# Sixteen copies of x in DRAM, one transfer for each wide load, weights laid out by partition

## The chip, the cores and the metric

The kernel runs on the 8 cores of one Trainium2 chip. Each core takes 256 of the 2048 rows of the batch, and the cores don't talk to each other. The metric is the device time in microseconds of the slowest core. The median of three runs before the change was 437.69 us (437.14 to 439.51).

## The reference, cut to what matters

39 embedding tables are looked up for each row of the batch (16 numbers each), which gives e, 39 fields by 16. A compressed interaction network of three layers follows, then a small tower:

```python
for i, S in enumerate([128, 128, 128]):
    Wr = Ws[i].reshape(39, Fk, S)                  # Fk = 39, 64, 64
    out = relu(einsum('bfd,bgd,fgs->bsd', x, h, Wr) + bs[i][None, :, None])
    h, direct = (out[:, :64], out[:, 64:])         # the last layer: direct = out
result = concatenate(directs, axis=1).sum(axis=-1)
y = relu(relu(concat([result, dense_ctx]) @ W_top1 + b_top1) @ W_top2 + b_top2) @ W_top3
```

So each layer needs, for each row and each of the 16 numbers, all products x[f] * h[g], and a matrix over the pairs (f, g). Layer 0 has x with itself, layers 1 and 2 have x with 64 fields of h.

## The kernel before, in words

**Tiles.** The 256 rows of a core go through in nine tiles: 16 rows, seven times 32, and 16 rows. A tile has 16 numbers for each row, so a full tile has 512 columns. A column is one (row, number); the 39 fields lie on partitions or on chunks.

**Chunks.** In layers 1 and 2, h lies on the partitions twice (64 + 64). A chunk is one product of VectorE: 128 partitions by 512 columns, where partitions 0 to 63 hold one field of x, repeated 64 times, and partitions 64 to 127 another. There are 20 chunks (WIDE_CHUNKS), one of them for field 38 alone. Layer 0 takes 7 chunks of 117 partitions: three groups of 39 fields, each beside the fields that follow at some distance, so it needs x with its first 20 rows repeated behind the 39 (WRAP).

**Where x comes from.** GpSimd gathers the embedding rows into SBUF (L391). SyncE stores them to x_rows in DRAM (store_fields, L433), field by field, 39 rows and the 20 wrapped ones; three transfers for each full tile. From x_rows SyncE then loads x_base (L442), x_pairs (L448), and x_wide (load_wide, L453 and L458). x_wide is the large one: for each chunk, two fields repeated over 64 partitions each. A half of a tile's wide load is 10 chunks; it goes out as one transfer to partitions 0 to 63 and one to 64 to 127, and the first half has one more over 128 partitions for field 38 (L453). Each reads one stretch of x_rows 64 times (a step of 0).

**What is stored where.** x_wide has three slots of half a tile (WIDE_RING). So tile j+1's first half may come when layer 2 of tile j-1 has been multiplied, and tile j's second half when the first half of layer 2 of tile j-1 has. x_base and x_pairs have one slot each. GpSimd's gathers run three tiles ahead (AHEAD).

**The order on SyncE** is written out by hand (L468 to L532). At the start: ids, then W0 and its mirrored copy, W1, the first part of W2, the biases, and after these store_fields(0), the rest of W2, and tile 0's loads; tile 0's wide load is cut in four parts (FIRST_WIDE). Then, for each tile j (L509): wait until layer 0 of tile j has been multiplied (wait_z_made), wait until the rows of tile j+1 have landed in DRAM (wait_stored), load base and pairs of j+1, the second half of j, the first half of j+1, and store the rows of tile j+2.

**The other engines.** VectorE multiplies (L590) in the order layer 1 of j, layer 0 of j+1, layer 2 of j. ScalarE rounds the products for the split matmuls (L783), GpSimd subtracts for the low parts (L376) between its gathers, and TensorE contracts (L660, L676 with split operands, L687 with whole ones). At the start ScalarE rounds the weights (weight_hi, L817), after it has waited for VectorE's addition of W0 and its mirror (L541).

Of the kernel before, what the change touches and what calls it, by code (L numbers as in the profile page):

```python
# [24 lines left out]
F32 = mybir.dt.float32  # L25
# [9 lines left out]
P = 128  # L35
HALF = 64
# [20 lines left out]

PAIRED = FIELDS // 2
WIDE_CHUNKS = PAIRED + 1


HALF_CHUNKS = WIDE_CHUNKS // 2
# [90 lines left out]
W2_FIRST = units(2)[W2_FIRST_UNITS[-1]][2]  # L153
# [63 lines left out]
def store_parts(j):  # L217

    n = GATHER_FIELDS[j]
    parts = [(0, 0, FIELDS // n, n), (FIELDS // n * n, FIELDS // n, 1, FIELDS % n),  # L220
             (FIELDS, 0, WRAP // n, n), (FIELDS + WRAP // n * n, WRAP // n, 1, WRAP % n)]
    return sorted((part for part in parts if part[3]), key=lambda part: part[1] + part[2])


def in_slot(j, counts):
# [2 lines left out]


LATER_GATHERS = [0] + GATHERS[1:]  # L230
STORES = [len(store_parts(j)) for j in range(TILES)]


def build(nc, t):
    with ExitStack() as ctx:
# [3 lines left out]
        def sem(name):  # L239
            return ctx.enter_context(nc.semaphore(name))  # L240
# [63 lines left out]
        w2_rest_loaded = sem("w2_rest_loaded")  # L304
# [4 lines left out]
        biases_loaded = sem("biases_loaded")  # L309
        base_loaded = sem("x_base_loaded")  # L310
        first_pairs_loaded = sem("first_pairs_loaded")
        pairs_loaded = sem("x_pairs_loaded")
# [66 lines left out]
        def wait_weights(eng, layers):  # L379

            for l in layers:
                eng.wait_ge(w_full_made[l], len(units(l)) - len(split_units(l)))
                eng.wait_ge(w_lo_made[l], len(split_units(l)))

        @block.gpsimd
        def _(pool):
            def gather(j, groups):

                for g in groups:
                    column = FIRST_GATHER[j] + g  # L390
                    pool.indirect_dma_start(  # L391
                        out=rows[:, j % AHEAD, g * DIM:(g + 1) * DIM], out_offset=None, in_=t["tables"],
                        in_offset=bass.IndirectOffsetOnAxis(ap=table_row[:, column:column + 1].bitcast(U32), axis=0),
                    ).then_inc(gathered[j % AHEAD] if j else first_gathered[g], 16)


            pool.wait_ge(ids_loaded, 16)
            nc.gpsimd.tensor_tensor(table_row[:, :], ids_and_starts[:, 0, :], ids_and_starts[:, 1, :], ALU.add
                                    ).then_inc(table_rows_made, 1)
            pool.wait_ge(table_rows_made, 1)  # L400
            for j in range(AHEAD):
                gather(j, range(GATHERS[j]))
            if EARLY_LO:
                pool.wait_ge(lo_made["pool"], EARLY_LO)

            for j in range(TILES):
                los = [(l, u) for l, u in ORDER if kind_of(l, u) == "pool" and not (l == 0 and j == LAST)]
                if j + AHEAD < TILES:
                    pool.wait_ge(x_stored[j % AHEAD], 16 * in_slot(j, STORES))
                for i, (layer, u) in enumerate(los):  # L410
                    if not lo_on_vector(j + (layer == 0), layer, u):
                        make_lo(pool, j + (layer == 0), layer, u)
                    if j + AHEAD < TILES:
                        gather(j + AHEAD, gathers_at(j + AHEAD, i))

        @block.sync
        def _(sp):
            def dram(j, row, pattern):

                return bass.AP(x_rows.tensor, X_ROWS * DIM * FIRST_ROW[j] + row * COLS[j], pattern)  # L420

            def store_fields(j):


                if j:
                    sp.wait_ge(gathered[j % AHEAD], 16 * in_slot(j, LATER_GATHERS))
                for row, g, gathers, fields in store_parts(j):
                    if j == 0:
                        for i in range(g, g + gathers):
                            sp.wait_ge(first_gathered[i], 16)  # L430
                    n = fields * TILE_ROWS[j]
                    src = rows[0:n, j % AHEAD, g * DIM:(g + gathers) * DIM].rearrange("p (f d) -> p f d", d=DIM)
                    sp.dma_start(dram(j, row, [[DIM, n], [GATHER_FIELDS[j] * COLS[j], gathers], [1, DIM]]), src  # L433
                                 ).then_inc(x_stored[j % AHEAD], 16)

            def window(j, row, lead, c0, c1):

# [32 lines left out]
            sp.wait_ge(pad_zero, 1)  # L470
            sp.dma_start(w_raw[0][0:PAIR_ROWS, :, :], t["W0"].rearrange("c r s -> r c s")).then_inc(w_loaded[0], 16)
            mirror = t["W0_mirror"].rearrange("c r s -> r c s")
            for g in range(1, PAIR_GROUPS):
                part = slice(g * FIELDS, (g + 1) * FIELDS)
                sp.dma_start(w0_mirror[part, 0, :], mirror[part, 0, :]).then_inc(w_loaded[0], 16)
            sp.dma_start(w0_mirror[0:PAIR_ROWS, 1:PAIR_CHUNKS, :],
                          mirror[:, 1:PAIR_CHUNKS, :]).then_inc(w_loaded[0], 16)

            def load_weights(layer, c0, c1):

                src = t[f"W{layer}"]
                if c0 == 0:
                    sp.dma_start(w_raw[layer][:, 0, :], bass.AP(src.tensor, (FIELDS - 1) * HALF * P,
                                                                [[0, 2], [P, HALF], [1, P]])).then_inc(w_loaded[layer], 16)
                    c0 = 1
                for half in range(2):
                    sp.dma_start(w_raw[layer][half * HALF:(half + 1) * HALF, c0:c1, :],  # L487
                                 bass.AP(src.tensor, (half * PAIRED + c0 - 1) * HALF * P,
                                         [[P, HALF], [HALF * P, c1 - c0], [1, P]])
                                 ).then_inc(w2_rest_loaded if c0 == W2_FIRST else w_loaded[layer], 16)  # L490

            load_weights(1, 0, WIDE_CHUNKS)
            load_weights(2, 0, W2_FIRST)
            for b, src in ((b0, t["b0"]), (b1, t["b1"]), (b2, t["b2"])):
                sp.dma_start(b[:, :], src.rearrange("(p o) -> p o", o=1)).then_inc(biases_loaded, 16)
# [39 lines left out]
        def _(dve):  # L535

            nc.vector.memset(w0_mirror[:, 0, :], 0.0).then_inc(pad_zero, 1)
            dve.wait_ge(w_loaded[0], 16 * 4)
# [229 lines left out]
        def _(act):  # L768
# [60 lines left out]
            def top2_relu(part):  # L829
                steps = TOP2 // P  # L830
                cols = TOP_PARTS[part]
                for m in range(steps):
                    act.wait_ge(top2_made, steps * part + m + 1)
                    nc.scalar.activation(act2[:, m, cols], top2_bank[m][:, cols], ACT.Relu,
                                         bias=bt2[:, m:m + 1]).then_inc(top2_out, 1)

            act.wait_ge(w0_added, 1)
            for u, _, _ in units(0):
                weight_hi(0, u)
            act.wait_ge(w_loaded[1], 16 * 3)  # L840
            for u, _, _ in units(1):
                weight_hi(1, u)
            act.wait_ge(w_loaded[2], 16 * 3)
# [6 lines left out]
            act.wait_ge(w2_rest_loaded, 16 * 2)  # L850
# [74 lines left out]
```

## Time and profile before

| what | value |
|---|---|
| median of three runs | 437.69 us |
| the profiled execution | 438.32 us |
| its span (core 1, the slowest) | 436.8 us |
| spans of all cores | 409.6 to 436.8 us |
| busy: TensorE matmul, VectorE, GpSimd, ScalarE | 77%, 64%, 59%, 42% |
| transfers issued by SyncE and ScalarE, share of 16 DMA engines | 70.3% |
| mean rate of all transfers | 146 GB/s |

The slices of the profile's page are the span in 40 equal parts of 10.9 us; a digit is the busy share in tenths, and 9 is 90% or more:

```profile
PE   0004573299769935999699989949997999989997
DVE  0220282376749807895879599929896899699430
PEclk9999557589689975999699999988999999999897
DMA  6814878997795999499969986997899489621000
GB/s 125 143 16 88 179 137 145 174 221 138 166 200 113 196 204 189 93 217 197 191 122 214 197 163 149 204 195 127 198 208 202 94 194 197 144 65 38 2 0 2
```

TensorE starts in the fourth slice, has gaps up to the sixteenth and shorter ones up to the 31st, and is nearly always busy in the last quarter. PEclk is the clock that TensorE was granted, in tenths. DMA is the mean busy share of the core's 16 DMA engines.

### The profile page before, as it was taken

Reading aid. Unit: us, or ns where it says so; the run is one execution under the profiler, and the core shown is the slowest. Engines: PE = TensorE matmul, PEld = TensorE weight load, DVE = VectorE, ACT = ScalarE, POOL = GpSimd, SP = SyncE. Lnnn points to the kernel's source line nnn. Section 1 sums busy time; section 2 is a strip of 40 time slices with the busy share of each in tenths; the row PEclk is TensorE's granted clock in tenths of the full one; section 3 lists DMA queues with packets and bytes.
Section 4 is the critical chain, followed back from the end, with each engine's and each line's share of the span. In section 5 each row is a group of like instructions: output and inputs, shape, how many; then the busy total and the mean of one; then the engine's idle time right before and its main releaser. Section 6 shows DMA issues by size and latency. Waiting matters only on the chain.

```text
span 436.8 us, 4805 instructions; the slowest of 8 cores (409.6 to 436.8 us)
## 1 busy us (share of the span) xinstructions
PE 334.7 (77%) x1183; PEld 224.3 (51%) x1183; DVE 281.1 (64%) x301; ACT 181.8 (42%) x260; POOL 259.2 (59%) x181
## 2 busy tenths in 40 slices
PE   0004573299769935999699989949997999989997
PEld 0002463165545613565466555626665666656896
DVE  0220282376749807895879599929896899699430
ACT  0320051154426503563455358404852556374332
POOL 5871023277738914797569789917775476566330
PEclk9999557589689975999699999988999999999897
DMA  6814878997795999499969986997899489621000
GB/s 125 143 16 88 179 137 145 174 221 138 166 200 113 196 204 189 93 217 197 191 122 214 197 163 149 204 195 127 198 208 202 94 194 197 144 65 38 2 0 2
DMA packets 36088, 63.85 MB, mean 146 GB/s; under 512 B 20390, under 2 KB 29536, under 8 KB 33322
## 3 DMA queue, kind: packets, MB, share of 16 engines
q1 hardware_dynamic: 33501, 62.88, 70.3%
q0 software_dynamic: 2560, 0.66, 2.6%
q8 instruction: 11, 0.18, 0.2%
q14 instruction: 16, 0.13, 0.1%
HBM read 62.56 MB, written 0.97 MB: 145 GB/s over the span
## 4 chain that ended last, share of the span: by engine, by line
DMA 39%; PE 31%; SPq 14%; DVE 6%; issue 6%; ACT 3%; POOL 1%; DVEq 0%; ACTq 0%; POOLq 0%
DMA x_wide<-x_rows 24%; DMA x_rows<-embedding_rows 15%; PE bank L687 11%; PE bank L676 10%; PE bank L660 6%; DVE z_pool L590 3%; SPq L458 3%; SPq L487 3%; SPq L448 2%; DVE z_full L590 2%; SPq L433 2%; PE bank L710 2%; ACT z_hi_pool L783 1%; PE bank L722 1%; SPq L430 1%
## 5 line engine op out<-in xcount | busy, mean ns | idle before, releaser
L376 POOL TENSOR_TENSOR z_lo_pool<-z_pool,z_hi_pool 128x1024 fp32r<-128x1024 f32 (+2 forms) x87 | 171.4, 1980 | 87.2 <-ACT z_hi_pool L783 71.5
L783 ACT ACTIVATE z_hi_pool<-z_pool 128x1024 fp32r<-128x1024 f32 (+4 forms) x98 | 83.4, 860 | 139.0 <-DVE z_pool L590 135.6
L687 PE MATMUL bank<-z_full,w_full 128*128 128x512 f32 (+4 forms) x318 | 133.8, 557 | 0.0
L590 DVE TENSOR_TENSOR z_pool<-x_wide,bank 128x1024 f32<-128x1024 f32 (+2 forms) x90 | 84.0, 950 | 56.3 <-DMA x_wide<-x_rows 42.6
L676 PE MATMUL bank<-z_hi_pool,w_hi 128*128 128x512 f32 (+3 forms) x160 | 75.0, 473 | 40.5 <-ACT z_hi_pool L783 40.5
L391 POOL DMA_INDIRECT embedding_rows<-in_tables,table_row x80 | 76.8, 960 | 41.5 <-DVE z_lo_pool L376 25.7
L687 PEld LDWEIGHTS bank<-z_full,w_full 128*128 128x128 f32 (+2 forms) x318 | 61.5, 196 | 46.6 <-issue 41.4
L590 DVE TENSOR_TENSOR z_full<-x_wide,bank 128x1536 f32<-128x1536 f32 (+5 forms) x45 | 70.5, 1566 | 3.9 <-PE bank L687 3.9
L676 PE MATMUL bank<-z_hi_pool,w_lo 128*128 128x512 f32 (+3 forms) x160 | 62.8, 396 | 0.0
L676 PEld LDWEIGHTS bank<-z_hi_pool,w_hi 128*128 128x128 f32 (+1 forms) x160 | 32.5, 203 | 57.3 <-issue 52.6
L660 PE MATMUL bank<-z_lo_pool,w_hi 128*128 128x512 f32 (+3 forms) x160 | 58.8, 440 | 0.0
L783 ACT ACTIVATE z_hi_own<-z_own 128x1024 fp32r<-128x1024 f32 (+4 forms) x53 | 42.8, 807 | 22.8 <-DVE z_own L590 20.1
L376 DVE TENSOR_TENSOR z_lo_own<-z_own,z_hi_own 128x1024 fp32r<-128x1024 f32 (+4 forms) x44 | 44.4, 1009 | 1.3 <-ACT z_hi_own L783 1.0
L590 DVE TENSOR_TENSOR z_own<-x_wide,bank 128x1024 f32<-128x1024 f32 (+2 forms) x45 | 41.0, 911 | 5.5 <-ACT bank L790 5.5
L676 PE MATMUL bank<-z_hi_own,w_hi 128*128 128x512 f32 (+3 forms) x79 | 31.8, 406 | 12.4 <-ACT z_hi_own L783 12.3
L660 PEld LDWEIGHTS bank<-z_lo_pool,w_hi 128*128 128x128 f32 (+1 forms) x160 | 30.8, 198 | 14.3 <-issue 10.2
L676 PEld LDWEIGHTS bank<-z_hi_pool,w_lo 128*128 128x128 f32 (+1 forms) x160 | 33.1, 207 | 9.2 <-issue 4.8
L790 ACT ACTIVATE bank<-bank,b 64x512 f32<-64x512 f32 (+1 forms) x36 | 21.7, 602 | 35.2 <-PE bank L660 23.1
L740 PE MATMUL bank<-z_pool 117*128 117x256 f32 x10 | 4.6, 647 | 34.6 <-issue 34.6
L676 PE MATMUL bank<-z_hi_own,w_lo 128*128 128x512 f32 (+3 forms) x79 | 31.1, 397 | 0.0
L590 DVE TENSOR_TENSOR z_full<-x_pairs,bank 117x1536 f32<-117x1536 f32 (+2 forms) x11 | 15.4, 1407 | 22.4 <-DMA x_pairs<-x_rows 22.4
L376 POOL TENSOR_TENSOR z_hi_pool<-z_pool,z_hi_pool 64x512 fp32r<-64x512 f32 (+1 forms) x9 | 10.4, 1152 | 31.5 <-ACT z_hi_pool L783 31.5
(49 smaller groups left out, 225.0 us busy)
## 6 DMA issues: line engine op xcount, KB each, us to landing
x_wide<-x_rows SPq DMA_DIRECT2D x14, 1280.0 KB
x_wide<-x_rows SPq DMA_DIRECT2D x14, 1152.0 KB
x_pairs<-x_rows SPq DMA_DIRECT2D x21, 390.0 KB
x_pairs<-x_rows SPq DMA_DIRECT2D x21, 156.0 KB
x_wide<-x_rows SPq DMA_DIRECT2D x2, 1216.0 KB
x_wide<-x_rows SPq DMA_DIRECT2D x9, 256.0 KB, 8.6
x_wide<-x_rows SPq DMA_DIRECT2D x6, 320.0 KB, 10.9
x_base<-x_rows SPq DMA_DIRECT2D x21, 78.0 KB
```

Of the source, the lines that this page charges most:

```text
L376: eng.tensor_tensor(lo[r], z_of(kind, n)[r, m, cols], hi[r].bitcast(F32), ALU.subtract).then_inc(lo_made[kind], 1)
L391: pool.indirect_dma_start(out=rows[:, j % AHEAD, g * DIM:(g + 1) * DIM], out_offset=None, in_=t["tables"], in_offset=bass.IndirectOffsetOn ...
L433: sp.dma_start(dram(j, row, [[DIM, n], [GATHER_FIELDS[j] * COLS[j], gathers], [1, DIM]]), src).then_inc(x_stored[j % AHEAD], 16)
L448: sp.dma_start(chunks_of(x_pairs, j, c0, c1)[g * FIELDS:(g + 1) * FIELDS], window(j, shift(0, g), [[COLS[j], FIELDS]], c0, c1)).then_inc(d ...
L458: sp.dma_start(wide_of(j, c0, c1)[half * HALF:(half + 1) * HALF], window(j, half * PAIRED - 1, [[0, HALF]], c0, c1)).then_inc(done, 16)
L487: sp.dma_start(w_raw[layer][half * HALF:(half + 1) * HALF, c0:c1, :], bass.AP(src.tensor, (half * PAIRED + c0 - 1) * HALF * P, [[P, HALF], ...
L590: nc.vector.tensor_tensor(out, fields, by, ALU.mult).then_inc(made[kind], 1)
L660: ins = nc.tensor.matmul(acc[:, cols], w_of[r, w, :], z[r, c - c0, :], start=False, stop=(final and c == c1 - 1))
L676: nc.tensor.matmul(acc[:, cols], part[layer][r, w, :], z_hi[kind][r, n % HI_RING[kind], c - c0, cols], start=(c == 0 and part is w_hi), st ...
L687: ins = nc.tensor.matmul(acc[:, cols], w_of, z_full[r, n % FULL_RING, c - c0, cols], start=(c == 0), stop=(final and c == c1 - 1))
L783: nc.scalar.activation(z_hi[kind][r, n % HI_RING[kind], m, 0:COLS[j]], z_of(kind, n)[r, m, 0:COLS[j]], ACT.Copy).then_inc(hi_made[kind], 1)
L790: nc.scalar.activation(out, acc[part, cols], ACT.Relu, bias=bias[part, :]).then_inc(done, 1)
```

## The change

Three things are changed.

- A second DRAM buffer, x_copies, holds for each tile 16 copies of a row of 20 chunks: the first eight have field 38 and fields 0 to 18, the last eight field 38 and fields 19 to 37. SyncE makes them by four DRAM to DRAM transfers a tile (copy_rows): one for the 20 wrapped rows of x_rows, two with 8 copies each, and one for field 38 with 16 copies. They stand right behind wait_stored(j+1), which moves ahead of wait_z_made(j, 0); the pair loads wait for all four. A half of a wide load is then one transfer to 128 partitions, with the source written as 16 rows read 8 times each. Tile 0 is loaded as before.
- The store has only the 39 rows (two transfers); the wrapped ones come by the copy. For tile 0, ScalarE stores the wrapped rows.
- W0, its mirror, W1 and W2 are laid out by partition on the host, so that each partition's weights are one stretch, and ScalarE issues their loads and the biases'. W2 is no longer loaded in two parts.

The core of the diff:

```diff
-    return sum(2 + i % 2 for i in range(1, n + 1) if i % WIDE_RING == n % WIDE_RING)
+    return sum(1 for i in range(1, n + 1) if i % WIDE_RING == n % WIDE_RING)
...
+        x_copies = nc.dram_tensor("x_copies", [TILES, COPIES, WIDE_CHUNKS * TILE], F32, kind="Internal").ap()
...
+            def copy_rows(j):
+
+                def copies(first, n, c0, chunks):
+                    return bass.AP(x_copies.tensor, (j * COPIES + first) * WIDE_CHUNKS * TILE + c0 * COLS[j],
+                                   [[WIDE_CHUNKS * TILE, n], [1, chunks * COLS[j]]])
+
+                sp.dma_start(dram(j, FIELDS, [[1, WRAP * COLS[j]]]),
+                             dram(j, 0, [[1, WRAP * COLS[j]]])).then_inc(x_copied, 16)
+                for half in range(2):
+                    sp.dma_start(copies(half * COPIES // 2, COPIES // 2, 1, PAIRED),
+                                 dram(j, half * PAIRED, [[0, COPIES // 2], [1, PAIRED * COLS[j]]])
+                                 ).then_inc(x_copied, 16)
+                sp.dma_start(copies(0, COPIES, 0, 1),
+                             dram(j, FIELDS - 1, [[0, COPIES], [1, COLS[j]]])).then_inc(x_copied, 16)
...
             def load_half(j, half):
                 c0, c1 = half * HALF_CHUNKS, WIDE_CHUNKS if half or j == LAST else HALF_CHUNKS
-                load_wide(j, c0, c1, wide_loaded[wide_place(j, c0) % WIDE_RING])
+                src = bass.AP(x_copies.tensor, j * COPIES * WIDE_CHUNKS * TILE + c0 * COLS[j],
+                              [[WIDE_CHUNKS * TILE, COPIES], [0, P // COPIES], [1, (c1 - c0) * COLS[j]]])
+                sp.dma_start(wide_of(j, c0, c1), src).then_inc(wide_loaded[wide_place(j, c0) % WIDE_RING], 16)
...
-            load_weights(1, 0, WIDE_CHUNKS)
-            load_weights(2, 0, W2_FIRST)
...
             store_fields(0)
-            load_weights(2, W2_FIRST, WIDE_CHUNKS)
             wait_stored(0)
...
             for j in range(LAST):
+                wait_stored(j + 1)
+                copy_rows(j + 1)
                 wait_z_made(sp, j, 0)
-                wait_stored(j + 1)
                 load_base(j + 1)
+                sp.wait_ge(x_copied, 16 * COPIES_A_TILE * (j + 1))
                 load_pairs(j + 1)
...
+            act.wait_ge(pad_zero, 1)
+            act.dma_start(w_raw[0][0:PAIR_ROWS, :, :], t["W0"].rearrange("r (c s) -> r c s", s=P)).then_inc(w_loaded[0], 16)
...
+            for l in (1, 2):
+                act.dma_start(w_raw[l][:, :, :], t[f"W{l}"].rearrange("r (c s) -> r c s", s=P)).then_inc(w_loaded[l], 16)
+            for b, src in ((b0, t["b0"]), (b1, t["b1"]), (b2, t["b2"])):
+                act.dma_start(b[:, :], src.rearrange("(p o) -> p o", o=1)).then_inc(biases_loaded, 16)
             act.wait_ge(w0_added, 1)
             for u, _, _ in units(0):
                 weight_hi(0, u)
+            for part in wrap_parts(0):
+                wait_first_gathers(act, part)
+                store_part(act, 0, part).then_inc(x_stored[0], 16)
```

## Rows read from the trace of the kernel before

**Rows 1.** The page's chain that ended last: shares by engine, then by line.

```profile
DMA 39%; PE 31%; SPq 14%; DVE 6%; issue 6%; ACT 3%; POOL 1%; DVEq 0%; ACTq 0%; POOLq 0%
DMA x_wide<-x_rows 24%; DMA x_rows<-embedding_rows 15%; PE bank L687 11%; PE bank L676 10%; PE bank L660 6%; DVE z_pool L590 3%; SPq L458 3%; SPq L487 3%; SPq L448 2%; DVE z_full L590 2%; SPq L433 2%; PE bank L710 2%; ACT z_hi_pool L783 1%; PE bank L722 1%; SPq L430 1%
```

**Rows 2.** The chain in order of time: start us, us, what.

```profile
74.89 35.02 DMA x_rows<-embedding_rows
...
143.11 23.39 DMA x_wide<-x_rows
166.66 1.23 DVE z_pool L590
...
313.62 18.86 DMA x_wide<-x_rows
332.64 1.23 DVE z_pool L590
```

**Rows 3.** Waits: engine, line, what it waited for: us in total, times, longest.

```profile
DVE z_pool L590 <- DMA x_wide<-x_rows: 42.6, 6, 15.2
SPq L466 <- DMA x_rows<-embedding_rows: 25.6, 8, 6.9
```

**Rows 4.** SyncE's queue at the start, in time: start us, us, what.

```profile
3.53 0.65 SPq L483 DMA_DIRECT2D x_wide<-in_W  x1
...
18.34 2.48 SPq L495 DMA_DIRECT2D b<-in_b  x3
22.82 13.93 SPq L433 DMA_DIRECT2D x_rows<-embedding_rows  x4
38.22 1.47 SPq L487 DMA_DIRECT2D x_wide<-in_W  x2
41.13 0.30 SPq L442 DMA_DIRECT2D x_base<-x_rows  x3
```

**Rows 5.** Timelines: a gather of GpSimd, an addition of VectorE, and core 5's SyncE.

```profile
9.64 0.94 POOL L391 DMA_INDIRECT embedding_rows<-in_tables,table_row  x1 [0.27 <-issue]
10.07 1.09 DVE L541 TENSOR_TENSOR z_pool<-z_pool 117x896 f32<-117x896 f32 x1 [8.74 <-DMA z_pool<-in_W_mirror]
25.09 1.25 SPq L442 DMA_DIRECT2D x_base<-x_rows  x3
```

**Rows 6.** SyncE's queue in the middle, the base loads of tiles 5 and 6.

```profile
222.22 1.24 SPq L442 DMA_DIRECT2D x_base<-x_rows  x3
...
263.46 1.24 SPq L442 DMA_DIRECT2D x_base<-x_rows  x3
```

**Rows 7.** Windows: stretch, busy us by engine, granted clock, DMA share, GB/s.

```profile
252.70:288.70 36.00, 35.94 (x121) 22.44 (x121) 30.99 (x29) 19.43 (x24) 31.66 (x20) 1.00 0.87 173
236.00:244.00 8.00, 8.00 (x29) 4.83 (x27) 8.00 (x9) 4.75 (x6) 7.62 (x5) 1.00 1.00 209
226.50:231.50 5.00, 5.00 (x18) 2.98 (x18) 5.00 (x6) 4.19 (x6) 4.63 (x3) 1.00 0.80 170
393.00:394.00 1.00, 1.00 (x6) 0.82 (x5) 1.00 (x2) 0.00 (x0) 1.00 (x1) 1.00 1.05 363
```

**Rows 8.** Transfers issued: what, count, KB each, us from issue to landing.

```profile
x_wide<-x_rows SPq DMA_DIRECT2D x14, 1280.0 KB
x_wide<-x_rows SPq DMA_DIRECT2D x14, 1152.0 KB
x_wide<-x_rows SPq DMA_DIRECT2D x9, 256.0 KB, 8.6
...
x_wide<-in_W SPq DMA_DIRECT2D x2, 320.0 KB
...
x_rows<-embedding_rows SPq DMA_DIRECT2D x7, 72.0 KB
...
x_rows<-embedding_rows SPq DMA_DIRECT2D x7, 40.0 KB
...
ids_and_starts<-in_ids_and_starts SPq DMA_DIRECT2D x1, 80.0 KB, 2.2
```

More of the change, by code:

```diff
@@ L59 @@
 WIDE_CHUNKS = PAIRED + 1
+COPIES = 16
 HALF_CHUNKS = WIDE_CHUNKS // 2
@@ L152 @@
 W2_FIRST_UNITS = [u for u, _, c1 in units(2) if 2 * c1 <= WIDE_CHUNKS + 2]
-W2_FIRST = units(2)[W2_FIRST_UNITS[-1]][2]
 assert all(PLAN[l][0][0] == 1 and PLAN[l][0][1] != "full" for l in (1, 2))
@@ L219, in store_parts, with wrap_parts @@
     n = GATHER_FIELDS[j]
-    parts = [(0, 0, FIELDS // n, n), (FIELDS // n * n, FIELDS // n, 1, FIELDS % n),
-             (FIELDS, 0, WRAP // n, n), (FIELDS + WRAP // n * n, WRAP // n, 1, WRAP % n)]
-    return sorted((part for part in parts if part[3]), key=lambda part: part[1] + part[2])
+    parts = [(0, 0, FIELDS // n, n), (FIELDS // n * n, FIELDS // n, 1, FIELDS % n)]
+    return [part for part in parts if part[3]]
+def wrap_parts(j):
+    n = GATHER_FIELDS[j]
+    parts = [(FIELDS, 0, WRAP // n, n), (FIELDS + WRAP // n * n, WRAP // n, 1, WRAP % n)]
+    return [part for part in parts if part[3]]
 def in_slot(j, counts):
@@ L230 @@
 LATER_GATHERS = [0] + GATHERS[1:]
-STORES = [len(store_parts(j)) for j in range(TILES)]
+STORES = [len(store_parts(j)) + (0 if j else len(wrap_parts(j))) for j in range(TILES)]
+COPIES_A_TILE = 4
 def build(nc, t):
@@ L303, in build @@
         w_loaded = [sem(f"w{l}_loaded") for l in range(3)]
-        w2_rest_loaded = sem("w2_rest_loaded")
         w0_added = sem("w0_added")
@@ L309, in build @@
         biases_loaded = sem("biases_loaded")
+        x_copied = sem("x_copied")
         base_loaded = sem("x_base_loaded")
@@ L383, in wait_weights, with dram, wait_first_gathers, store_part @@
                 eng.wait_ge(w_lo_made[l], len(split_units(l)))
+        def dram(j, row, pattern):
+            return bass.AP(x_rows.tensor, X_ROWS * DIM * FIRST_ROW[j] + row * COLS[j], pattern)
+        def wait_first_gathers(eng, part):
+            _, g, gathers, _ = part
+            for i in range(g, g + gathers):
+                eng.wait_ge(first_gathered[i], 16)
+        def store_part(eng, j, part):
+            row, g, gathers, fields = part
+            n = fields * TILE_ROWS[j]
+            src = rows[0:n, j % AHEAD, g * DIM:(g + gathers) * DIM].rearrange("p (f d) -> p f d", d=DIM)
+            return eng.dma_start(dram(j, row, [[DIM, n], [GATHER_FIELDS[j] * COLS[j], gathers], [1, DIM]]), src)
         @block.gpsimd
@@ L417, in _ @@
         def _(sp):
-            def dram(j, row, pattern):
-                return bass.AP(x_rows.tensor, X_ROWS * DIM * FIRST_ROW[j] + row * COLS[j], pattern)
             def store_fields(j):
@@ L426, in store_fields @@
                     sp.wait_ge(gathered[j % AHEAD], 16 * in_slot(j, LATER_GATHERS))
-                for row, g, gathers, fields in store_parts(j):
+                for part in store_parts(j):
                     if j == 0:
[L429 to L434, printed above, removed]
+                        wait_first_gathers(sp, part)
+                    store_part(sp, j, part).then_inc(x_stored[j % AHEAD], 16)
+            def copy_rows(j):
[10 more added lines that the diff above has]
+                             dram(j, FIELDS - 1, [[0, COPIES], [1, COLS[j]]])).then_inc(x_copied, 16)
             def window(j, row, lead, c0, c1):
@@ L468, in _ @@
             sp.dma_start(ids_and_starts[:, :, :], t["ids_and_starts"]).then_inc(ids_loaded, 16)
[L470 to L490, printed above, removed]
-            load_weights(1, 0, WIDE_CHUNKS)
-            load_weights(2, 0, W2_FIRST)
-            for b, src in ((b0, t["b0"]), (b1, t["b1"]), (b2, t["b2"])):
-                sp.dma_start(b[:, :], src.rearrange("(p o) -> p o", o=1)).then_inc(biases_loaded, 16)
             store_fields(0)
-            load_weights(2, W2_FIRST, WIDE_CHUNKS)
             wait_stored(0)
@@ L537, in _ @@
             nc.vector.memset(w0_mirror[:, 0, :], 0.0).then_inc(pad_zero, 1)
-            dve.wait_ge(w_loaded[0], 16 * 4)
+            dve.wait_ge(w_loaded[0], 16 * 3)
             r = slice(0, PAIR_ROWS)
@@ L835, in top2_relu @@
                                          bias=bt2[:, m:m + 1]).then_inc(top2_out, 1)
+            act.wait_ge(pad_zero, 1)
+            act.dma_start(w_raw[0][0:PAIR_ROWS, :, :], t["W0"].rearrange("r (c s) -> r c s", s=P)).then_inc(w_loaded[0], 16)
+            mirror = t["W0_mirror"].rearrange("r (c s) -> r c s", s=P)
+            act.dma_start(w0_mirror[FIELDS:PAIR_ROWS, 0, :], mirror[FIELDS:PAIR_ROWS, 0, :]).then_inc(w_loaded[0], 16)
+            act.dma_start(w0_mirror[0:PAIR_ROWS, 1:PAIR_CHUNKS, :], mirror[:, 1:PAIR_CHUNKS, :]).then_inc(w_loaded[0], 16)
+            for l in (1, 2):
+                act.dma_start(w_raw[l][:, :, :], t[f"W{l}"].rearrange("r (c s) -> r c s", s=P)).then_inc(w_loaded[l], 16)
+            for b, src in ((b0, t["b0"]), (b1, t["b1"]), (b2, t["b2"])):
+                act.dma_start(b[:, :], src.rearrange("(p o) -> p o", o=1)).then_inc(biases_loaded, 16)
             act.wait_ge(w0_added, 1)
@@ L839, in _ @@
                 weight_hi(0, u)
-            act.wait_ge(w_loaded[1], 16 * 3)
+            for part in wrap_parts(0):
+                wait_first_gathers(act, part)
+                store_part(act, 0, part).then_inc(x_stored[0], 16)
+            act.wait_ge(w_loaded[1], 16)
             for u, _, _ in units(1):
                 weight_hi(1, u)
-            act.wait_ge(w_loaded[2], 16 * 3)
+            act.wait_ge(w_loaded[2], 16)
             for u in W2_FIRST_UNITS:
@@ L849, in _ @@
             w2_owed = [u for u, _, _ in units(2) if u not in W2_FIRST_UNITS]
-            act.wait_ge(w2_rest_loaded, 16 * 2)
             for j in range(TILES):
@@ L890, with by_partition, wide_weights @@
     W0 = given["L0_rec_W0"]
+    def by_partition(chunks):
+        return np.ascontiguousarray(chunks.transpose(1, 0, 2)).reshape(chunks.shape[1], -1)
+    def wide_weights(W):
+        W = W.reshape(FIELDS, HALF, P)
+        c = np.arange(1, WIDE_CHUNKS)
+        low, high = (np.concatenate([W[FIELDS - 1:], W[half * PAIRED + c - 1]]) for half in range(2))
+        return by_partition(np.concatenate([low, high], axis=1))
     tables = [given[f"tbl_{i}"] for i in range(FIELDS)]
@@ L895 @@
         "tables": np.concatenate(tables, axis=0),
-        "W0": W0[(f * FIELDS + partner).ravel()].reshape(shape),
-        "W0_mirror": W0[(partner * FIELDS + f).ravel()].reshape(shape),
-        "W1": given["L0_rec_W1"], "W2": given["L0_rec_W2"],
+        "W0": by_partition(W0[(f * FIELDS + partner).ravel()].reshape(shape)),
+        "W0_mirror": by_partition(W0[(partner * FIELDS + f).ravel()].reshape(shape)),
+        "W1": wide_weights(given["L0_rec_W1"]), "W2": wide_weights(given["L0_rec_W2"]),
         "b0": given["L0_rec_b0"], "b1": given["L0_rec_b1"], "b2": given["L0_rec_b2"],
```

## The prediction, made before the result was known

> **What bounds the kernel now.** I read the profile's chain first: 39% of the span is DMA, and by line 24% is x_wide loads and 15% the stores of gathered rows to x_rows [rows 1]. TensorE matmuls hold 31%. The chain in order of time then shows two phases. Until 143 us the links are stores that SyncE waits for, one of them 35.02 us long; from there to 333 us each link is an x_wide load of 19 to 23 us, and the product on VectorE (L590) that follows it starts a new tile's second half [rows 2]. The first of these products starts at 166.66, the fifth at 332.64: four periods of 41.5 us. The waits name the same two sources: VectorE stands 42.6 us for x_wide, and SyncE stands eight times for a store's landing before it may issue the next tile's loads [rows 3].
>
> Why a period is 41.5 us: SyncE's transfers run in the order in which they are issued. base and pairs of a tile are issued when the store of its rows has landed; the second half of the tile before follows, then the tile's own first half, then the next store, which must land before the next base. From one L442 to the next, 222.22 to 263.46, are 41.2 us [rows 6]. That ring is the bound. TensorE is not: from 252.7 to 288.7, one tile's worth of matmuls between two stalls, it was busy 35.94 of 36.00 us at a granted clock of 1.00 [rows 7]. So 36 us is the floor of a period.
>
> **The rate of a wide load.** While only wide halves of 64 partitions moved (236 to 244 us), the 16 DMA engines were full (share 1.00) and brought 209 GB/s. When the top weights came (393 to 394 us, 128 partitions in one transfer), the same full engines brought 363 GB/s [rows 7]. A tile's wide load is 2 x 1280 + 2 x 1152 + 256 KB = 5.24 MB [rows 8]: 25.1 us at 209, 14.4 us at 363. If one 128-partition transfer gets the second rate, 10.7 us go from each tile, half of it from each half. Bounds: 0 and 10.7. I take the upper end, because the row with the same destination shape (128 partitions, long enough to fill the engines) has it; that the source is different (16 rows read 8 times each instead of 128 rows) is the doubt, and the rivals carry it.
>
> **The copies, added per tile.** After the store has landed SyncE issues four DRAM to DRAM transfers, and the pairs wait for all four (base doesn't). Issue: L442's three take 1.24 us, 0.41 each [rows 6], so 1.7. Landing of a small transfer: 2.2 us [rows 8]. Data: the two large ones are 8 rows of 38.9 KB each. I take it that they run on 8 engines, since the row of 39-partition pair loads shows a transfer that leaves engines unused: share 0.80, 170 GB/s [rows 7], near 13 of 16. Then each of 8 engines moves 78 KB: at 363/16 = 22.7 GB/s 3.4 us, at 209/16 = 13.1 GB/s 6.0 us. From the store's landing to x_copied: about 1.3 + 2.2 + 3.4 to 6.0 = 6.9 to 9.5 us; base's 1.24 us of issue, which stood there already, goes beside it. Net 5.7 to 8.2 us; no DRAM to DRAM transfer is in the trace, so as bounds I keep 3 (issue and base hide the rest) and 12 (half the lower rate). I take 6.5. It is on the path, since nothing else is in the ring at that point. The wrapped rows leave the store, 40 KB beside 72 that stay [rows 8]. SyncE stands 25.6 us for eight landings, 3.2 each [rows 3]; a third of it is 1.1, with 0 as the other bound; I take 0.5.
>
> The Trainium skill speaks against this step: "DMA: Bandwidth & Descriptors", section "Rules for kernel authors", says that an outermost dimension of fewer than 16, such as a zero-stride broadcast of copies, confines a transfer to that many engines. The 0.80 of the pair loads agrees with its companion rule on divisors (39 gives 13). With all 16 engines the copies would cost some 2 us less by the rows' rates.
>
> **The order on SyncE.** wait_stored and the copies move ahead of wait_z_made(j, 0). Behind them in the queue stand base, pairs and the half loads. Today SyncE waits for both before base anyway, and the store is the later of the two, so the move itself costs 0; if the copies land late, pairs and the second half behind them are late by as much, which is the 6.5 above. Fewer issues (one for two or three) save under 2 us of SyncE that is idle there: 0.
>
> **The start.** SyncE issues W1 and W2 from 3.53 to 18.34, then biases, and issues tile 0's stores only from 22.82; the rest of W2 at 38.22 and base(0) at 41.13 [rows 4]. Tile 0's last gather is issued by 10.6 [rows 5]. After the change SyncE goes straight to the store: 10.6 + 2.2 landing + about 1 for two issues + 2.2 landing gives 16 for base(0). ScalarE's share (three wrapped parts' gathers and two stores) lies beside it: its weight issues cost 8 x 0.41 = 3.3 us from about 1.3, the addition of W0 that it waits for today is at 10.07 [rows 5] and comes earlier, and it then holds only its own weight roundings behind a wait for gathers that land by then. Gain 25.1 us. Core 5 issued base(0) at 25.09 [rows 5]; on core 1 the four stores alone took SyncE 13.93 us [rows 4], with no wait that the trace shows. If that slowness goes with the time and not with the work, what is won is nearer to core 5's: 25.1 - 16 = 9 is the lower bound. I take 25 because the slowest cores are those with the long start.
>
> The skill page named above, in "Issuing engines are not separate DMA queues", says that issuing from another engine saves only the sequencer's time, usually small beside the transfer. By it this step would gain nearly nothing. Here the issue itself is the 15 us between the first two rows of [rows 4], so the measurement decides for the gain.
>
> **Sum, core 1.** Start: -25.1. From base(0) to base(2), which follows the store that lands at 74.89 + 35.02 = 109.9 [rows 2], 68.8 us: wide loads of tile 1 -10.7, two copies +13, two stores -1, the rest of W2 (2 x 320 KB [rows 8], 0.66 MB at 209) -3.1: -1.8. From base(2) to the first product at 166.66: two halves -10.7, one copy +6.5, store -0.5: -4.7. Four periods: 41.5 - 10.7 + 6.5 - 0.5 = 36.8 by the ring, floor 36.0; I take 37: -18. After 332.64 TensorE bounds it: 0. Total -49.6. The profiled execution took 438.32 (span 436.8), 0.6 above the median of 437.69: 388.
>
> **Rivals.**
> A, slower: the one transfer keeps 209 GB/s. Its source gives each row to 8 neighbouring partitions, so the engines may be dealt neighbouring partitions in step and meet at the same part of the memory, as with 64. For it: every x_wide row so far is at 209. Against: the 363 at 128 partitions. Then the ring is 41.5 + 6 per period. Sum: -25.1 + 8.9 + 6 + 24 = +14: 452 (427 with copies of 3 us). Each microsecond that a tile's wide load loses less than 10.7 costs six, so it is slower as soon as a tile's wide load saves less than 2.3 of its 25.1 us. "DMA: Bandwidth & Descriptors", section "The descriptor swizzle", gives a fixed dealing for a transfer of 128 partitions, and "SBUF — State Buffer", section on the port swizzle, says which partitions share a port; no run here shows which dealing this source gets. Chance 0.20.
> B, in part: the rate lands halfway, 5.35 us saved a tile. Then a period is 42.1: -25.1 + 3.6 + 0.7 + 2.6 = -18: 420. Copies of 12 us beside the full rate come to 426 in the same way (+9.2, +0.8, +3.2). For it: eight cores load at once, and the 363 is one core's row. Chance 0.20.
> C, no change: between A and B, start gain and copies cancel: 438. Chance 0.07.
> The forecast has 0.53; in it, if the start gives only 9 us, 404; with copies of 3 us, 374, the periods held by the floor.
>
> **Numbers.** Forecast 388, its own range 374 to 404. The range that holds 8 in 10 takes in B and the cheaper A: 372 to 444. No change means within 0.5%, what a measurement here can tell. Faster: forecast and B, 0.73; same 0.07; slower 0.20.
>
> **What would show it.** Right: base(0) issued near 16; in a stretch with only x_wide moving about 360 GB/s at full share; L442 to L442 near 37 us; TensorE busy nearly throughout from tile 3 on; waits of VectorE for x_wide under 10 us. The copies: 7 to 9 us between the last copy's store landing and the first pair issue. Wrong: 209 GB/s at full share in the wide stretch (A), a period above 41, or base(0) still after 25.

## The result and the profile after

The changed kernel is slower: 458.5 us (median of 4 runs, 456.84 to 459.21) against 437.41 us (434.8 to 439.51) of the kernel before beside it. The ratio is 1.048, 95% interval 1.0415 to 1.0544. The forecast was 388. Medians here and below are over all runs of a kernel, while ratios and intervals use only the runs in the faster of the two states that a kernel's runs show, so a ratio need not be the quotient of two medians. The profiled execution took 459.21 us, its slowest core (core 1) spans 457.6.

The page's chain of the changed kernel, shares of the span by engine and the first lines of the waits (engine, line, what it waited for: us in total, times, longest) answer to [rows 1, 3]:

```profile
DMA 48%; PE 23%; issue 9%; SPq 8%; DVE 6%; ACT 2%; POOL 2%; DVEq 0%; ACTq 0%; POOLq 0%
```

```profile
DVE z_pool L598 <- DMA x_wide<-x_copies: 69.6, 7, 20.6
...
SPq L499 <- DMA x_rows<-embedding_rows: 58.6, 8, 14.8
...
SPq L520 <- DMA x_copies<-x_rows: 18.7, 7, 3.7
```

DMA's share of the chain was 39% and is 48%; TensorE's was 31% and is 23%. TensorE's busy time hardly changed (334.7 us before, 337.9 after), so the loss is waiting. VectorE's wait for the wide loads grew from 42.6 to 69.6 us, and SyncE's for the stores from 25.6 to 58.6. Part of the second growth is only a move: the wait for the store now stands ahead of the wait for layer 0's products, which took SyncE 21.4 us before and nothing now. A new wait of 18.7 us, for the copies, stands beside them.

The windows (stretch, busy us by engine, granted clock, DMA share, GB/s) show why. In two of these stretches the wide loads in the new form, one transfer over 128 partitions, are nearly all that moves:

```profile
70.00:80.00 10.00, 10.00 (x42) 6.95 (x41) 7.22 (x13) 5.64 (x10) 7.42 (x7) 0.85 1.00 214
...
252.00:256.00 4.00, 0.00 (x0) 0.00 (x0) 0.00 (x0) 0.00 (x0) 0.00 (x0) 0.75 1.02 217
```

Full engines, 214 and 217 GB/s: the 209 of [rows 7], not its 363. In the second stretch TensorE, VectorE, ScalarE and GpSimd all stand still.

SyncE's queue in time (start us, us, what) answers to [rows 4, 6]:

```profile
18.60 1.27 SPq L473 DMA_DIRECT2D x_base<-x_rows  x3
21.34 7.32 SPq L479 DMA_DIRECT2D x_pairs<-x_rows  x6
...
52.48 2.61 SPq L479 DMA_DIRECT2D x_pairs<-x_rows  x6
...
221.62 0.51 SPq L458 DMA_DIRECT2D x_rows<-x_rows  x1
...
229.43 2.61 SPq L479 DMA_DIRECT2D x_pairs<-x_rows  x6
```

base(0) went out at 18.60 instead of 41.13. In the middle of the kernel the copies stand ahead of everything: from the first copy's issue (221.62) to the first pair's (229.43) are 7.8 us, where base's 1.24 us stood before. The chain in order of time (start us, us, what) gives the new period:

```profile
160.82 1.23 DVE z_pool L598
...
352.32 1.23 DVE z_pool L598
```

From the first to the fifth of these second halves (352.32 - 160.82) / 4 = 47.9 us a period; before it was 41.5 [rows 2]. The first one starts 5.8 us earlier than before, the fifth 19.7 us later.

### The profile page after: what moved, and what is told of

Read it like the earlier page. It is cut to its first block, busy times and chain, and to the rows that moved or that the text cites. A ratio compares the mean times of both kernels' runs of the same rounds, so it can differ in the third digit from the quotient of the medians.

```text
span 457.6 us, 4805 instructions; the slowest of 8 cores (444.3 to 457.6 us)
## 1 busy us (share of the span) xinstructions
PE 337.9 (74%) x1183; PEld 225.7 (49%) x1183; DVE 281.6 (62%) x301; ACT 181.7 (40%) x260; POOL 259.3 (57%) x181
## 4 chain that ended last, share of the span: by engine, by line
DMA 48%; PE 23%; issue 9%; SPq 8%; DVE 6%; ACT 2%; POOL 2%; DVEq 0%; ACTq 0%; POOLq 0%
DMA x_rows<-embedding_rows 20%; DMA x_wide<-x_copies 16%; PE bank L695 8%; PE bank L684 8%; DMA embedding_rows<-in_tables,table_row 7%; DMA x_copies<-x_rows 5%; PE bank L668 4%; SPq L479 3%; DVE z_pool L598 3%; ACT z_hi_pool L791 2%; PE bank L718 2%; SPq L461 1%; PE bank L730 1%; POOL z_lo_pool L384 1%; DVE z_lo_own L384 1%
## 5 line engine op out<-in xcount | busy, mean ns | idle before, releaser
L598 DVE TENSOR_TENSOR z_pool<-x_wide,bank 128x1024 f32<-128x1024 f32 (+2 forms) x90 | 84.1, 951 | 87.2 <-DMA x_wide<-x_copies 69.6
L684 PE MATMUL bank<-z_hi_pool,w_hi 128*128 128x512 f32 (+3 forms) x160 | 77.8, 490 | 71.6 <-ACT z_hi_pool L791 71.2
L684 PEld LDWEIGHTS bank<-z_hi_pool,w_hi 128*128 128x128 f32 (+1 forms) x160 | 33.6, 210 | 89.1 <-issue 84.1
L684 PE MATMUL bank<-z_hi_pool,w_lo 128*128 128x512 f32 (+3 forms) x160 | 64.6, 408 | 0.0
L684 PEld LDWEIGHTS bank<-z_hi_pool,w_lo 128*128 128x128 f32 (+1 forms) x160 | 34.2, 214 | 9.9 <-issue 5.3
L668 PE MATMUL bank<-z_lo_own,w_hi 128*128 128x512 f32 (+3 forms) x79 | 25.5, 398 | 0.0
L684 PEld LDWEIGHTS bank<-z_hi_own,w_hi 128*128 128x128 f32 (+1 forms) x79 | 16.9, 213 | 17.1 <-issue 14.0
```

The lines of the kernel that those rows point to most:

```text
L598: nc.vector.tensor_tensor(out, fields, by, ALU.mult).then_inc(made[kind], 1)
L668: ins = nc.tensor.matmul(acc[:, cols], w_of[r, w, :], z[r, c - c0, :], start=False, stop=(final and c == c1 - 1))
L684: nc.tensor.matmul(acc[:, cols], part[layer][r, w, :], z_hi[kind][r, n % HI_RING[kind], c - c0, cols], start=(c == 0 and part is w_hi), st ...
```

## The experiments

Theory 1: how a transfer is dealt to the engines decides its rate; with 16 source rows read by 8 neighbouring partitions each, the DMA engines write at the same time to partitions that share a way into the memory. Theory 2: the same DRAM bytes are read too often. Theory 3: rows of 20 KB are slow whatever their source.

**The shapes by themselves.** A kernel that only loads, with fifteen steps, each waited for; what differs is the list of source rows, written [step, count] (R is the step to the next row, P is 128). The first is the changed kernel's, 16 rows read 8 times each; the second is one row for all, the third 128 different rows:

```
step("s", lambda e: e.dma_start(x_wide[ALL], rows(0, [R, 16], [0, 8])))
step("s", lambda e: e.dma_start(x_wide[ALL], rows(200, [0, P])))
step("s", lambda e: e.dma_start(x_wide[ALL], rows(400, [R, P])))
step("s", lambda e: e.dma_start(x_wide[ALL], rows(600, [R, 32], [0, 4])))
step("s", lambda e: e.dma_start(x_wide[ALL], rows(700, [R, 64], [0, 2])))
step("s", lambda e: e.dma_start(x_wide[ALL], rows(800, [R, 2], [0, 64])))
...
```

> The kernel only loads: 15 transfers one after the other, each waited for, the whole list twice; nothing is computed. Each load brings 128 partitions x 20480 B (2.62 MB) and differs only in the source: 16 rows read by 8 neighbours each (the changed kernel's), one row read by all 128, 128 different rows, 32 rows x 4, 64 x 2, 2 x 64, 128 overlapping rows 2 KB apart, 8 x (16 rows) in turns, two transfers of 64 partitions with one row each (the kernel before's) or 64 different rows each, the same two on two queues, and two that GpSimd issues; then the copies of 8 rows and one copy of 16 rows from DRAM to DRAM. Theory 1 (how a transfer is dealt to the engines, so which partitions are written in step): 16 x 8 takes 2.62 MB / 209 GB/s = 12.5 us plus some 2 us of landing, every source that is one list of 128 takes 7.2 us plus 2 (363 GB/s), whether its rows are the same or different; two transfers of 64 take 12.5 plus 2 with one row and with 64 different rows alike. Theory 2 (the same DRAM bytes read many times): different rows take 7.2 plus 2, over 128 and over 64 partitions alike; every repeated row takes 12.5 plus 2. Theory 3 (rows of 20 KB are slow whatever their source): all take 12.5 plus 2. Copies: two of 8 rows x 38.9 KB about 5 to 6 us by the changed kernel's 23 GB/s per engine; one copy of 16 rows about the same with all 16 engines, for as many bytes.

Its chain in order of time (start us, us, what), first round, in the order of the list (the sixth, L253, is the piece of 50.48):

```profile
1.05 15.73 DMA x_wide<-in_tables
...
16.86 10.65 DMA x_wide<-in_tables
27.57 11.11 DMA x_wide<-in_tables
38.74 10.47 DMA x_wide<-in_tables
49.27 10.21 DMA x_wide<-in_tables
59.54 0.63 SPq L253
60.17 50.48 another core or an unknown queue
110.71 9.87 DMA x_wide<-in_tables
120.65 27.35 DMA x_wide<-in_tables
148.06 0.53 SPq L256
...
148.68 14.67 DMA x_wide<-in_tables
163.41 0.47 SPq L258
...
163.97 14.75 DMA x_wide<-in_tables
178.79 14.60 DMA x_wide<-in_tables
...
194.04 15.41 DMA x_wide<-in_tables
...
210.01 9.08 DMA x_wide<-in_tables
...
219.18 0.68 SPq L264
...
220.01 4.69 DMA x_copies<-in_tables
...
224.82 4.12 DMA x_copies<-in_tables
```

Of the three only theory 1 is left. 16 x 8 takes 15.73 us; one row for all 128 takes 10.65, 128 different rows 11.11, 32 x 4 10.47, 64 x 2 10.21, overlapping rows 9.87. Reading one row 128 times is fast, so theory 2 is out; these rows are 20 KB too, so theory 3 is out. Nor are the loads cut differently: each of these six is 144 packets, but a row of 20 KB keeps its engine for about 1.6 us with 16 x 8 and for about 0.8 with the fast lists. So the list of source rows decides the rate.

Two transfers of 64 partitions, counted from the issue of the first (148.06 and 163.41), take 15.3 us with one row each and with 64 different rows each. Put on two queues they take 14.60: little is won. GpSimd's queue shows the same pair, 15.41 for 16 x 8 and 9.08 for one row. 2 x 64 takes 50 us and 8 x 16 27 us, with 0.12 and 0.51 of the engines' time busy, near 2 and 8 of 16. Two copies of 8 rows take 5.5 us from the issue of the first (219.18), and one of 16 rows, for the same bytes, 4.12. So the rule on short outermost dimensions, which the prediction cites from the Trainium skill and weighs at some 2 us, is worth 1.4 here, and 0.8 of that is the second issue. The Trainium skill, "DMA: Bandwidth & Descriptors", section "Rules for kernel authors", advises one 128-partition transfer in place of two for the halves. The measurement decides that this is worth 4 to 5 us with one of the fast source lists and nothing with 16 x 8.

**Which partitions get in each other's way.** Again loads alone, one row of 60 KB to one partition; only the partitions differ:

```
...
sp.dma_start(x_wide[0:128:8], rows(60, 16)).then_inc(landed, 16)
...
sp.dma_start(x_wide[0:32:4], rows(100, 8)).then_inc(landed, 16)
...
sp.dma_start(x_wide[0:64:32], rows(160, 2)).then_inc(landed, 16)
...
```

> Loads alone again, one at a time, twice: each brings different rows of 60 KB, one row to one partition, and differs only in which partitions are written: 0 to 15; 0, 2 .. 30; 0, 4 .. 60; 0, 8 .. 120 (16 rows each); 0 to 7; 0, 4 .. 28; 0, 8 .. 56 (8 rows each); then two rows to 0 and 1, 0 and 4, 0 and 32, 0 and 64. In the loads of whole halves an engine alone took 761 ns for a row of 20 KB (26.9 B/ns), in the slow shapes 1598 ns (12.8). At 26.9 B/ns a row of 60 KB takes 2.3 us, with some 2.5 us of issue and landing 4.8; with two engines in one way 4.7, so 7.2; with four 9.2, so 11.7. Theory (engines that write at the same time to partitions with a common way into the memory share its rate; which ones those are follows the map that the Trainium skill gives, SBUF - State Buffer, Door 1: bits 2 to 4 and bit 6 of the partition's number): 0 to 15 11.7 us, step 2, 4 and 8 7.2 us each; 0 to 7 11.7, step 4 4.8, step 8 7.2; 0 and 1 7.2, 0 and 4 4.8, 0 and 32 7.2, 0 and 64 4.8. Rival (each engine is slowed by something of its own, not by where it writes): every load takes the same, 4.8 us.

SyncE's queue in time, second round; each issue follows the landing of the one ahead, so the distance to the next line is a load's time. L253 is 0 to 15, then steps 2, 4, 8 (16 rows); L261 is 0 to 7, then steps 4, 8 (8 rows); L267 on are 0 with 1, 4, 32, 64:

```profile
81.63 0.33 SPq L253 DMA_DIRECT2D x_wide<-in_tables  x1
93.01 0.57 SPq L255 DMA_DIRECT2D x_wide<-in_tables  x1
100.22 0.52 SPq L257 DMA_DIRECT2D x_wide<-in_tables  x1
107.42 0.49 SPq L259 DMA_DIRECT2D x_wide<-in_tables  x1
114.52 0.29 SPq L261 DMA_DIRECT2D x_wide<-in_tables  x1
125.09 0.70 SPq L263 DMA_DIRECT2D x_wide<-in_tables  x1
130.27 0.59 SPq L265 DMA_DIRECT2D x_wide<-in_tables  x1
137.44 0.23 SPq L267 DMA_DIRECT2D x_wide<-in_tables  x1
143.35 0.63 SPq L269 DMA_DIRECT2D x_wide<-in_tables  x1
148.49 0.47 SPq L271 DMA_DIRECT2D x_wide<-in_tables  x1
155.77 0.47 SPq L273 DMA_DIRECT2D x_wide<-in_tables  x1
160.81 0.25 SPq L276 DMA_DIRECT2D out_y<-y_row  x1
```

0 to 15 take 11.4 us, steps 2, 4 and 8 take 7.2, 7.2 and 7.1; 0 to 7 take 10.6, step 4 5.2, step 8 7.2; 0 and 4 5.1, 0 and 64 5.0, 0 and 32 7.3. The rival (all alike) is out: where the rows are written decides. Only 0 and 1 fall between the expected values: 5.9. The map of the Trainium skill ("SBUF — State Buffer", section "Door 1: The DMA port swizzle") agrees in the other ten. The fourth set, 0, 8, .. 120, is what 16 x 8 writes first if each engine takes one copied row and its 8 neighbours in order: 16 engines, two to a way. By the share of the 16 engines in the stretch of each load, a row took 4.6 us there and 3.0 in 0, 4, .. 28, where no two share a way. That the engines take the partitions in this order is not shown, as the records hold no addresses; it is what fits both runs.

**The start alone.** The changed kernel without the copies; wide halves, wrapped rows (tile 0's apart) and the order of the waits as before:

```
-                sp.dma_start(wide_of(j, c0, c1), src).then_inc(wide_loaded[wide_place(j, c0) % WIDE_RING], 16)
+                load_wide(j, c0, c1, wide_loaded[wide_place(j, c0) % WIDE_RING])
...
-                copy_rows(j + 1)
...
-                sp.wait_ge(x_copied, 16 * COPIES_A_TILE * (j + 1))
```

> The kernel before with the start of the changed one: weights laid out by partition and issued by ScalarE, tile 0's wrapped rows stored by ScalarE; every later tile stores its wrapped rows and loads its wide halves as before. If the start is worth what base(1) and base(2) gained in the changed kernel (15.5 us) and the period returns to 41.2 us: 437.4 - 15.5 = 422 (range 417 to 427). If the start's gain is taken back by the first tiles' transfers, that move up into one another: 432 to 438. Period between two base loads 41 to 42 us in both.

419.64 us against 437.84 of the kernel before beside it, ratio 0.9558 (0.944 to 0.9676): the start is worth 18.2 us, and that gain is not taken back.

**The start and the wrap copy**, the run above with the first of the four copies and its wait. With it come the shorter store and the earlier wait for the store, as in the changed kernel:

```
+                sp.dma_start(dram(j, FIELDS, [[1, WRAP * COLS[j]]]),
+                             dram(j, 0, [[1, WRAP * COLS[j]]])).then_inc(x_copied, 16)
...
+                sp.wait_ge(x_copied, 16 * COPIES_A_TILE * (j + 1))
```

> As the run with the start alone, and the wrapped rows of tiles 1 to 8 by one DRAM to DRAM copy that the pairs wait for; wide loads as before. If a copy costs its issue and its landing in the ring (0.4 + 2.2 us, less 0.5 for the shorter store): +2.1 a period, 7 periods, some 14 us over the start alone: 436. If base's issue and the store that got shorter hide it: within 4 us of the start alone.

424.98 us, ratio 0.9703 (0.9592 to 0.9814): 5.3 us over the start alone, but the intervals overlap. It is nearer to the second expectation (within 4 us), most of it hidden.

**All copies, not read**: the changed kernel, with the wide halves loaded as before.

```
-                sp.dma_start(wide_of(j, c0, c1), src).then_inc(wide_loaded[wide_place(j, c0) % WIDE_RING], 16)
+                load_wide(j, c0, c1, wide_loaded[wide_place(j, c0) % WIDE_RING])
```

> The changed kernel with all four copies a tile made and waited for as there, but the wide halves loaded as in the kernel before (two transfers of 64 partitions, from x_rows), so nothing reads the copies. Theory 1 and 2 (one transfer over 128 partitions with 16 x 8 source runs no faster than the two of 64): the same time as the changed kernel, 458 within 4, period 47.6 us. If the one transfer is itself slower or faster than the two: the difference to 458, six to seven times what a tile's wide load loses or gains. Against the start alone it tells the price of the copies: theory says 7 us x 5 to 6 periods = 35 to 42 us.

462.86 us, ratio 1.0614 (1.0521 to 1.0708). The other three copies cost 37.9 us over the run above, 5.4 for each of the seven tiles that the prediction's sum counts. The changed kernel, which reads them, is 4.4 us below, with overlapping intervals: the one transfer gives back little or nothing. Part by part: -18.2 (start) + 5.3 (wrap, with the order) + 37.9 (copies) - 4.4 (one transfer) = +20.6, against 458.5 - 437.4 = +21.1. That this comes out proves nothing, since each run is compared with the one above it; what it shows is where the 21 us lie.

**32 copies**, so that each row has 4 readers, not 8:

```
-COPIES = 16
+COPIES = 32
```

> The changed kernel with one number changed: 32 copies instead of 16, so that each copied row is read by 4 neighbouring partitions instead of 8 (in the loads alone this shape took 7.6 to 8.2 us for 2.62 MB, 16 x 8 took 13.1 to 13.5). Theory 1 (the dealing): the wide stretch runs at 320 to 360 GB/s, 5 us less for each half; the copies are twice the bytes, but 16 rows a transfer use 16 engines where 8 rows used 8, so each engine moves the 78 KB that it moved before and the copies cost the same. Period 47.6 - 10 to 11 = 36.6 to 37.6; time 458.5 less 11 to base(2), 11 to the first product, 4 x 10.5: 394 (386 to 404). Rival (in the whole kernel, with eight cores and VectorE and ScalarE working beside it, the wide load keeps 209 GB/s, or twice the copied bytes cost what it saves): 450 to 475.

407.74 us, ratio 0.9296 (0.9235 to 0.9357). One number turns the loss into a gain. A window in which little but wide loads moves (columns as above), and SyncE's queue around the copies:

```profile
213.00:219.00 6.00, 6.00 (x22) 3.87 (x21) 2.48 (x2) 1.44 (x2) 5.41 (x3) 1.00 1.00 407
```

```profile
228.62 0.53 SPq L458 DMA_DIRECT2D x_rows<-x_rows  x1
...
239.41 2.62 SPq L479 DMA_DIRECT2D x_pairs<-x_rows  x6
```

407 GB/s at full share where the changed kernel had 214 to 217. VectorE's wait for the wide loads falls from 69.6 to 23.7 us. The time is 14 us above the expectation. "The copies cost the same" was wrong: from first copy to first pair are 10.8 us, not 7.8, and the period is 39 us (four from the base load at 154.27 to the one at 310.35), not 36.6 to 37.6.

**One row, no copies**: the start alone, with each wide half loaded by one transfer from one row (field 38 by one of its own, as before). It leaves out that the upper 64 partitions need other fields.

```
+                sp.dma_start(wide_of(j, c0, c1), window(j, -1, [[0, P]], c0, c1)).then_inc(done, 16)
```

> The run with the start alone, with the wide halves of tiles 1 to 8 loaded by one transfer straight from x_rows in which all 128 partitions read one and the same row; no copies. It leaves out that the upper 64 partitions need other fields than the lower ones. It gives the fast shape without any copy, so it prices the forecast's step on the rate by itself. Theory (the dealing decides): wide stretch at 320 to 360 GB/s in the whole kernel too; the period falls from 41 us to TensorE's floor of 36 to 37: 419.6 less 4 x 4.5 for the periods, less 10 for tile 1 and less 10 up to the first product: 382 (374 to 392). Rival (in the whole kernel one row read by 128 partitions is held to 209 GB/s as the 64-partition loads are): 417 to 422.

380.91 us, ratio 0.8655 (0.8579 to 0.8731): the fast rate alone is worth 38.7 us on top of the start, as theory 1 says. One row read by everybody is fast in the whole kernel too, 367 GB/s:

```profile
203.00:209.00 6.00, 6.00 (x22) 3.87 (x21) 6.00 (x6) 3.53 (x5) 5.82 (x4) 1.00 0.98 367
```

**32 copies, waited for later**: two edits at once: the wrapped rows are stored as before, without a copy, and SyncE waits for the copies only ahead of the half that reads them.

```
-                sp.dma_start(dram(j, FIELDS, [[1, WRAP * COLS[j]]]),
-                             dram(j, 0, [[1, WRAP * COLS[j]]])).then_inc(x_copied, 16)
...
-                sp.wait_ge(x_copied, 16 * COPIES_A_TILE * (j + 1))
                 load_pairs(j + 1)
...
+                sp.wait_ge(x_copied, 16 * COPIES_A_TILE * (j + 1))
                 load_half(j + 1, 0)
```

> As the run with 32 copies, but tiles 1 to 8 store their wrapped rows as the kernel before does (no wrap copy), and SyncE waits for the copies not ahead of the pairs but ahead of the tile's own first wide half, the first transfer that reads them. If the copies' price in the ring is mostly their landing and their wait: base, pairs and the second half of the tile before then cover it, a period falls to TensorE's 36 us, and the time is 5 to 10 us under the run with 32 copies, 384 to 390. Rival: the period is at TensorE's floor already, or the copies' bytes then delay the pairs by as much: within 3 us of the run with 32 copies.

397.97 us, ratio 0.9118 (0.903 to 0.9207), 9.8 us below the run with 32 copies, the 5 to 10 expected; the 384 to 390 were missed, as that run was itself above its forecast. So some 10 us of the copies' price lay in the wait ahead of the pairs and in the wrap copy; the two were not parted. A window of 60 us:

```profile
150.00:210.00 60.00, 60.00 (x202) 38.40 (x201) 56.05 (x52) 34.35 (x42) 53.80 (x36) 0.98 0.85 218
```

TensorE is busy in all 60.00 us; the ring is no longer the bound there. What is left ahead of it, in the chain in order of time:

```profile
61.62 26.52 DMA x_rows<-embedding_rows
89.41 8.35 DMA x_copies<-x_rows
...
126.48 20.17 DMA x_wide<-x_copies
```

**Stores ahead of the wide loads** in the first two tiles:

```
             load_pairs(0)
+            store_fields(1)
             for part, (c0, c1) in enumerate(FIRST_WIDE):
                 load_wide(0, c0, c1, first_wide_loaded[part])
-            store_fields(1)
...
                 load_pairs(j + 1)
+                if j == 0:
+                    store_fields(2)
```

> As the run with 32 copies and the late wait, but SyncE issues tile 1's store ahead of tile 0's wide loads, and tile 2's store ahead of tile 1's two wide halves instead of behind them; same bytes, same waits. In the run before it TensorE holds the chain from 147 us on; ahead of that stand two stores of 26.5 and 19.5 us, each issued behind wide halves. Theory (a store's landing there is the queue of wide data ahead of it): base(2) comes 10 to 20 us earlier, the first product that TensorE-bound work follows 5 to 12 us earlier, and the time is 386 to 393 against 398. Rival (the gathers, or SyncE's slow issue up to 41 us, set those stores): within 3 us of 398.

394.47 us, ratio 0.9004 (0.8911 to 0.9096), the fastest of those that leave nothing out, but only 3.5 us below the run before it, with overlapping intervals: above the 386 to 393 of the theory, and not shown to differ from the rival. The chain of its slowest core, core 3, shows where the gain went:

```profile
59.92 12.14 DMA x_rows<-embedding_rows
...
73.33 24.33 DMA x_copies<-x_rows
```

The store lands sooner (12.14 us instead of 25.07 on core 3 of the run before), and the copies of that tile, which now stand behind the same wide data, take 24.33 instead of 10.14.

## Why the prediction was wrong, point by point

- **The bound** (the ring of store, base, pairs, wide halves) was right: what lengthens the ring (the copies) costs time, and what shortens it (the fast rate) gives it back until TensorE is the bound. In the run with the late wait the same matmuls (L696 x8 in the chain) then return every 35.8 us (154.25, 190.01, 225.75), at the floor of 36.
- **"The rate of a wide load" is the step that failed.** It took the upper end, 363 GB/s and 10.7 us a tile, from the row with the same destination shape. The changed kernel's wide stretch shows 214 to 217. That row's source was a list of 128 rows, this one's 16 x 8, and the source is what decides: 15.73 us against 9.87 to 11.11 for the same bytes to the same partitions. The step named this doubt and still chose the far end; the two rows shared one side of the transfer, not both. The gain per tile was right in size: two halves by some 5 us each, had the list been 32 x 4. So was its price in the whole kernel: 38.7 us measured with one row, where the prediction's terms without copies add up to 10.7 + 10.7 + 4 x 5.5 = 43.4. The step makes nearly all of the miss: without the gain the terms come out 10.7 + 10.7 + 4 x 10.5 = 63.4 us longer, and the start makes the other 7 of the 70 between 388 and 458.5.
- **The copies** were right in size: 6.5 us net a tile, less 0.5 for the store; measured (37.9 + 5.3) / 7 = 6.2 for wrap and copies together. 7.8 us from first copy to first pair lies in the 7 to 9 named. The reason given, 8 engines for a transfer of 8 rows, is shown for a load (8 x 16, 0.51 of the engines' time) and not for the copies. With 16 rows a transfer and twice the bytes it would have left the price alone, and that rose by 3.0 us a tile. So the total is in part luck.
- **The order on SyncE** was costed at nothing and no run tests it apart from the copies.
- **The start** was mis-sized: 25.1 taken, 18.2 measured alone, inside the stated 9 to 25. base(0) came at 18.60, not 16, and its lead of 22.5 us over the kernel before was down to 15.6 at base(1) (48.14 against 63.75). The slowness of SyncE on this core went with the time and not with the work, the case that the step names for its lower bound: the six pair issues took 7.32 us at 21.34 and 2.61 us at 52.48, and steps of 0.7 us end at 41.1 us in both kernels. What makes them slow stays open.
- **Rival A** is what happened, in the rate and in the size: 452 worked out, 458.5 measured; the start's 7 us are the difference. Its sentence that the engines may be dealt neighbouring partitions in step is the theory that the experiments support: the source list decides, and so does the place written; the order of the dealing was not seen. It had 0.20, and its full price lay outside the range.
- **Rivals B and C** did not occur.

## What to carry to other kernels

A rate read from a row holds for a transfer that is like it on both sides: compare the list of source rows as well as the partitions before taking a rate from one row to another. When a transfer fills its engines and still moves half of what another full one does, time the same bytes with other source lists by themselves; here 32 x 4 instead of 16 x 8 made the difference between 458 and 408 us. Then place the wait for an added copy at its first reader: with one copy fewer, that was worth another 10 us.

## What the runs showed of the hardware

- One row read by all 128 partitions is as fast as 128 different rows (10.65 and 11.11 us for 2.62 MB); 2 x 64 and 8 x 16 take 50 and 27 us, at 0.12 and 0.51 of the engines' time.
- A 128-partition load from 16 rows read 8 times each fills the engines and moves 214 to 217 GB/s; from 32 rows read 4 times each it moves 407.
- Twice the copied bytes on twice the rows of a transfer did not come in the same time: 10.8 us against 7.8 from first copy to first pair, with both halves' copies going from DRAM to DRAM.
- On core 1 SyncE is slow between some 21 and 41 us whatever it issues: four stores in 13.93 us before the change [rows 4], six pair issues in 7.32 after it, against 2.61 for the same six later. No run tried its cause.
